# Edge network over 128 small graphs: small stages on two pairs of graphs at once, inputs packed on the host, GELU on two units

**Trace summary.** The page is one execution under the profiler, slowest core; times in us unless marked ns, Lnnn a source line. Parts: engine busy times, 40 slices in busy tenths (PEclk is TensorE's granted clock), DMA queues, the critical chain, the costliest instruction groups (busy, mean ns, idle before and its releaser), DMA issues.

```text
span 840.1 us, 32847 instructions
## 1 busy us (share of the span) xinstructions
PE 764.0 (91%) x10885; PEld 527.0 (63%) x10885; DVE 712.8 (85%) x1133; ACT 658.6 (78%) x1156; POOL 568.9 (68%) x1566
## 2 busy tenths in 40 slices
PE   2599999989999899998999999998999989999996
PEld 1367666656666566665666666665666656666654
DVE  8499998779998798886988878987888979988995
ACT  2299988769888788886877868878788869888884
POOL 5777776757777677765766757667577766767741
PEclk9999999989999999998999989999899999999998
DMA  2667766665676666675666656766566766666650
GB/s 58 172 159 182 173 174 155 155 174 143 164 178 157 152 177 165 153 173 136 159 172 152 162 138 167 173 156 159 145 163 160 186 154 157 173 166 167 170 136 11
DMA packets 217860, 130.72 MB, mean 156 GB/s; under 512 B 87281, under 2 KB 195185, under 8 KB 217713
## 3 DMA queue, kind: packets, MB, share of 16 engines
q1 hardware_dynamic: 217712, 128.70, 61.3%
HBM read 69.93 MB, written 58.72 MB: 153 GB/s over the span
## 4 chain that ended last, share of the span: by engine, by line
SPq 36%; DMA 23%; PE 22%; issue 12%; DVE 4%; POOL 1%; ACT 1%; DVEq 0%; POOLq 0%; ACTq 0%
DMA store_w<-rwT 18%; PE up L881 9%; SPq L295 8%; PE msg L899 7%; SPq L327 7%; SPq L328 6%; DMA lsta<-store_s 4%; SPq L339 3%; SPq L297 3%; SPq L334 3%; DVE z L728 2%; SPq L320 2%; PE p L841 1%; SPq L306 1%; PE p L862 1%
## 5 line engine op out<-in xcount | busy, mean ns | idle before, releaser
L728 DVE TENSOR_TENSOR z<-up,rwa 128x1024 f32<-128x1024 f32 x512 | 611.9, 1216 | 96.9 <-PE up L881 63.3
L605 ACT ACTIVATE g<-z 128x1024 f32<-128x1024 f32 x512 | 533.9, 1064 | 92.5 <-DVE z L728 87.2
L881 PE MATMUL up<-gmov,lsta 114*128 114x512 f32 x1024 | 363.3, 448 | 42.6 <-issue 21.0
L899 PE MATMUL msg<-g,wsel 128*32 128x128 f32 x8192 | 281.7, 279 | 0.0
L899 PEld LDWEIGHTS msg<-g,wsel 128*32 128x32 f32 x8192 | 211.6, 111 | 92.6 <-issue 61.7
L881 PEld LDWEIGHTS up<-gmov,lsta 114*128 114x128 f32 x1024 | 174.0, 207 | 88.8 <-issue 43.2
L449 POOL TENSOR_TENSOR nt<-y 128x64 f32<-128x64 f32 x192 | 57.3, 298 | 94.7 <-DVE y L688 84.6
L450 POOL TENSOR_TENSOR nt<-nt,ve 128x64 f32<-128x64 f32 x192 | 62.7, 327 | 15.0
L451 POOL TENSOR_TENSOR nt<-newton_c,nt 128x64 f32<-128x64 f32 x192 | 61.7, 322 | 15.0
L501 POOL TENSOR_TENSOR vpe<-mv,eps 128x1 f32<-128x1 f32 x64 | 12.1, 190 | 77.1 <-DVE mv L709 77.1
L549 ACT COPY xT<-p 128x128 f32<-128x128 f32 x64 | 17.1, 267 | 47.7 <-PE p L834 47.7
(11 more groups left out here) (110 smaller groups left out, 843.1 us busy)
## 6 DMA issues: line engine op xcount, KB each, us to landing
store_b<-ab_hl SPq DMA_DIRECT2D x128, 256.0 KB
gmov<-store_b SPq DMA_DIRECT2D x128, 256.0 KB, 4.0
gmov<-store_a SPq DMA_DIRECT2D x64, 256.0 KB, 4.5
store_a<-ab_hl SPq DMA_DIRECT2D x128, 64.0 KB
store_s<-s_hl SPq DMA_DIRECT2D x64, 128.0 KB, 2.9
lsta<-store_s SPq DMA_DIRECT2D x128, 64.0 KB
xin<-in_x SPq DMA_DIRECT2D x64, 64.0 KB, 2.9
store_w<-rwT SPq DMA_DIRECT2D x64, 64.0 KB, 4.1
```

The lines of the kernel that those rows point to most:

```text
L605: nc.scalar.activation(g[:, u % GELU_RING], z[:, u % GELU_RING], ACT.Gelu).then_inc(g_done, 1)
L728: nc.vector.tensor_tensor(z[:, u % GELU_RING], up[u % 2][:], r.unsqueeze(2).to_broadcast([128, TILES, D]), ALU.mult).then_inc(z_done, 1)
L881: last = nc.tensor.matmul(up[u % 2][:, 4 * par:4 * par + 4, :].rearrange("q t f -> q (t f)"), selector[:, h], gmov[k.ring(2)][0:K_ROWS, 2 ...
L899: last = nc.tensor.matmul(msg[k.ring(2)][32 * c:32 * c + 32, 0:D], ws[:, at0:at0 + 32], g[:, u % GELU_RING, tile, :], start=(u == 0 and tl ...
```

**Timings so far.**

- median of three runs: 844.41 us
- span of the profiled execution: 840.1 us
- TensorE (PE) busy: 764.0 us (91%)
- VectorE (DVE) busy: 712.8 us (85%)
- ScalarE (ACT) busy: 658.6 us (78%)
- GpSimd (POOL) busy: 568.9 us (68%)
- DMA of the kernel: 128.70 MB, 217712 packets, 61.3% of 16 engines' span
- chain that ended last: SP's queue 36%, DMA 23%, PE 22%, issue 12%, DVE 4%

**Task.**

```python
def _mlp(x, W1, b1, g, beta, W2, b2):
    h = x @ W1 + b1
    mu = jnp.mean(h, axis=-1, keepdims=True)
    var = jnp.var(h, axis=-1, keepdims=True)
    h = (h - mu) * jax.lax.rsqrt(var + LN_EPS) * g + beta
    h = jax.nn.gelu(h, approximate=False)
    return h @ W2 + b2
...
edge_feat = jnp.concatenate([ei, ej], axis=-1)
edge_out = _mlp(edge_feat, We1, be1, ge, bge, We2, be2)
w = adjacency * (1.0 - jnp.eye(n, dtype=slots.dtype))
messages = jnp.einsum('bij,bijd->bid', w, edge_out)
delta = _mlp(jnp.concatenate([slots, messages], axis=-1), Wn1, bn1, gn, bgn, Wn2, bn2)
return slots + delta
```

**Change tried.** Two pairs make a quad, and the small stages run once for a quad, on tiles twice as wide; the eight edge units of a pair stay as they are. The host packs x in four layouts (transposed, transposed in two orders, plain) and the edge weights into one input, so that the transposes of x and of the weights and the weights' trip through DRAM are gone. The first-layer products lose the third block (the node network's share of x, which is now a matmul of its own later). The products are stored once and repeated by the loads. The row sums of the weights come from a column of ones behind g. GELU takes two units in one instruction. gmov and lsta have one buffer for each pair of the quad, as before two in all. GpSimd's Newton iteration stays; the first quad's runs on VectorE. The core of the diff:

```diff
-UNITS = 8
+UNITS = 16
...
-GELU_RING = 8
-RING = 4
-BODY = 8
-FIRST, LAST = 4, 60
+Z_RING = 8
+X_RING = 4
+BODY = 4
+FIRST, LAST = 4, 28
...
+                if k.looped or k.c >= X_RING:
+                    sp.wait_ge(h_full, (k - X_RING).count())
+                    sp.wait_ge(xb_done, (k - X_RING).count())
+                sp.dma_start(xin[:, k.ring(X_RING)].rearrange("q a c -> q (a c)"), at(xw, k)).then_inc(x_in[k.ring(X_RING)], 16)
+            def store_products(k):
+                sp.wait_ge(lo_done, k.count())
+                sp.dma_start(at(store_ab, k).rearrange("a m l q f -> q (a m l) f"),
+                             ab_hl[:].bitcast(F32).rearrange("q a m l f -> q (a m l) f")).then_inc(ab_stored, 16)
...
+                if k.looped or k.c >= 1:
+                    sp.wait_ge(z_done, (k - 1).unit_count(8 * pair + 7))
+                if pair == 0:
+                    sp.wait_ge(ab_stored, k.count(16))
...
+                src = at(store_ab, k)[pair, 1].rearrange("l (jl ph) f -> (l jl) ph f", ph=4)
+                sp.dma_start(gv[K_B:K_A].rearrange("q ph (t f) -> q ph t f", t=4),
+                             src.unsqueeze(2).to_broadcast([64, 4, 4, D])).then_inc(g_in[pair], 16)
+                src = at(store_ab, k)[pair, 0].rearrange("l (r p) f -> (l r) (p f)", p=8)
                 sp.dma_start(gv[K_A:K_S].rearrange("q (h par) x -> q h (par x)", h=2),
+                             src.unsqueeze(1).to_broadcast([32, 2, 8 * D])).then_inc(g_in[pair], 16)
...
+            def load_s(k, pair):
+                if pair == 0:
+                    sp.wait_ge(s_stored, k.count(16))
+                lv = lsta[pair][:].bitcast(F32)
+                sv = at(store_s, k)[pair].rearrange("c (par i) j -> c par (i j)", par=2)
+                for par in range(2):
+                    sp.dma_start(lv[K_S:K_S + 16, par],
+                                 sv[:, par].rearrange("c (tl x) -> c tl x", tl=4)).then_inc(l_in[pair], 16)
...
+                    load_x(k + 2)
+                if k.exists():
+                    load_g(k, 1)
+                    load_s(k, 1)
...
+                    store_std(k + 1)
+                    store_rT(k + 1)
+                    load_r(k + 1)
+                    load_g(k + 1, 0)
+                    load_s(k + 1, 0)
+                if (k + 2).exists():
+                    store_products(k + 2)
...
+                w = xin[:, k.ring(X_RING), :, XW:XW + 64]
+                nc.gpsimd.tensor_tensor(wsel[k.ring(2)][:, :, 0:4].rearrange("q (a t) p -> q a t p", a=2),
+                                        w.unsqueeze(3).to_broadcast([128, 2, 64, 4]),
+                                        mask.unsqueeze(1).to_broadcast([128, 2, 64, 4]), ALU.mult).then_inc(wsel_done, 1)
...
+                nc.gpsimd.tensor_tensor(vb[:], v_r[:].unsqueeze(1).to_broadcast([128, 2, D]),
+                                        ms[:, :, D:D + 1].to_broadcast([128, 2, D]), ALU.mult).then_inc(pool_vb, 1)
...
-                nc.scalar.activation(g[:, u % GELU_RING], z[:, u % GELU_RING], ACT.Gelu).then_inc(g_done, 1)
...
+            def edge_gelu(k, b):
+                act.wait_ge(z_done, k.unit_count(2 * b + 1))
+                s = 2 * b % Z_RING
+                nc.scalar.activation(g[:, s:s + 2, :, 0:D].rearrange("q s t f -> q (s t) f"),
+                                     z[:, s:s + 2].rearrange("q s t f -> q (s t) f"), ACT.Gelu).then_inc(g_done, 1)
...
+            def first_newton():
+                dve.wait_ge(y_done, 1)
+                for n, c in enumerate(NEWTON_C):
+                    link(nc.vector.scalar_tensor_tensor(out=nt[:, 0], in0=y[:], scalar=-1.0, in1=y[:],
+                                                        op0=ALU.mult, op1=ALU.mult))
+                    link(nc.vector.tensor_tensor(nt[:, 1], nt[:, 0], ve[:], ALU.mult))
+                    if n < 2:
+                        link(nc.vector.scalar_tensor_tensor(out=y[:], in0=nt[:, 1], scalar=3 * c * c, in1=y[:],
+                                                            op0=ALU.add, op1=ALU.mult))
+                    else:
+                        for a in range(2):
+                            last = nc.vector.scalar_tensor_tensor(
+                                out=r[:, :, a],
+                                in0=nt[:, 1, a].rearrange("q (jl h) -> q jl h", h=2), scalar=3 * c * c,
+                                in1=y[:, a].rearrange("q (jl h) -> q jl h", h=2), op0=ALU.add, op1=ALU.mult)
+                        last.then_inc(r_done, 1)
...
-            def transpose_x(k, free=None):
-                pe.wait_ge(x_in[k.ring(RING)], k.count4(16))
-                if free:
-                    pe.wait_ge(*free)
-                nc.tensor.transpose(p1[:, 0:128], xin[:, k.ring(RING), :], ident[:]).then_inc(xT_full, 1)
...
+            def feature_products(k):
+                pe.wait_ge(x_in[k.ring(X_RING)], k.count4(16))
+                xT = xin[:, k.ring(X_RING), :, XT:XT + 128]
+                nc.tensor.matmul(p1[:, 0:256], w1c[:, 0], xT, start=True, stop=True)
+                nc.tensor.matmul(p1[:, 256:512], w1c[:, 1], xT, start=True, stop=True).then_inc(abT_full, 1)
+            def node_products(k):
+                for a in range(2):
+                    nc.tensor.matmul(p0[:, 256 * a:256 * a + D], xin[:, k.ring(X_RING), a, XA:XA + 128], w_ab[:, 0],
+                                     start=True, stop=True)
+                    last = nc.tensor.matmul(p0[:, 256 * a + D:256 * a + 2 * D], xin[:, k.ring(X_RING), a, XB:XB + 128],
+                                            w_ab[:, 1], start=True, stop=True)
+                last.then_inc(ab_full, 1)
...
+            def transpose_r(k):
                 pe.wait_ge(r_done, k.count())
...
+                nc.tensor.transpose(p0[:, 0:128], r[:].rearrange("q jl a h -> q (jl a h)"), ident).then_inc(rT_full, 1)
...
+                for u in (2 * b, 2 * b + 1):
+                    tq = u % 4
+                    for tl0 in range(2):
+                        for c in range(4):
+                            tile = 4 * (c // 2) + 2 * (c % 2) + tl0
+                            at0 = SLOT * (TILES * u + tile) - 16 * tl0 - 4 * tq
+                            last = nc.tensor.matmul(msg[pair][32 * c:32 * c + 32, 0:D + 1], ws[:, at0:at0 + 32],
+                                                    g[:, u % Z_RING, tile, 0:D + 1], start=(u % 8 == 0 and tl0 == 0),
+                                                    stop=(u % 8 == 7 and tl0 == 1))
...
+                    nc.tensor.matmul(o, mT[:, a], wc[:], start=True, stop=False)
+                    last = nc.tensor.matmul(o, xin[:, k.ring(X_RING), a, XT:XT + 128], w_h[:], start=False, stop=True)
...
+    nodes = x.reshape(QUADS, 2, 128, D)
+    edges = adj.reshape(QUADS, 2, 2, 4, 4, 4, 32, 2).transpose(0, 5, 6, 1, 7, 4, 2, 3).reshape(QUADS, 128, 2, 64)
+    xT = nodes.transpose(0, 3, 1, 2)
+    xA = xT.reshape(QUADS, D, 2, 8, 16).transpose(0, 1, 2, 4, 3).reshape(xT.shape)
+    xB = xT.reshape(QUADS, D, 2, 2, 32, 2).transpose(0, 1, 2, 4, 5, 3).reshape(xT.shape)
+    xw = np.concatenate([xT, xA, xB, nodes.transpose(0, 2, 1, 3), edges], axis=3)
```

More of the change, by code:

```diff
@@ L62, in __add__ @@
     def __add__(self, d):
-        return Pair(self.c + d, self.turn, self.looped)
+        return Quad(self.c + d, self.turn, self.looped)
     def __sub__(self, d):
@@ L91, in unit_count, with batch_count, build @@
         return self.turn * (BODY * UNITS) + self.c * UNITS + u + 1
+    def batch_count(self, b):
+        return self.turn * (BODY * UNITS // 2) + self.c * (UNITS // 2) + b + 1
 def schedule(engine, iteration):
     for c in range(FIRST):
-        iteration(Pair(c))
+        iteration(Quad(c))
     with engine.Fori(0, (LAST - FIRST) // BODY) as turn:
         for c in range(BODY):
[L100 to L105, removed]
+            iteration(Quad(FIRST + c, turn, True))
+    for c in range(LAST, QUADS + 2):
+        iteration(Quad(c))
+def build(nc, xw, w1_in, w2_in, const_in, select_in, out):
     ctx = ExitStack()
@@ L133, in build @@
-        rows = sb("rows", [128, 5, D])
-        be1_r, ge_r, bge_r, bn1_r, bn2_r = (rows[:, n, :] for n in range(5))
-        cols = sb("cols", [128, 4])
+        store_ab = dram("store_ab", (QUADS, 2, 2, 2, 128, D))
+        store_s = dram("store_s", (QUADS, 2, 4, 128, N))
+        store_r = dram("store_r", (QUADS, 4, 128, 32))
+        w1 = sb("w1", [128, W1_COLS])
+        w2 = sb("w2", [128, W2_COLS])
+        const = sb("const", [128, CONST_COLS])
+        select = sb("select", [128, 16 * N])
@@ new lines, in build @@
+        ident = const[:, C_ID:C_ID + 128]
+        mask = const[:, C_MASK:C_MASK + 256].rearrange("q (t p) -> q t p", p=4)
+        ones_a = const[:, C_ONES:C_ONES + N]
+        ones_b = const[:, C_ONES + N:C_ONES + 2 * N]
+        rowmask = const[:, C_ROWS:C_ROWS + 16].rearrange("q (m t) -> q m t", m=4)
+        be1_r, ge_r, bge_r = (w1[:, o:o + D] for o in (BE1_R, GE_R, BGE_R))
```

(208 more changed lines are left out.)

750 lines of the change are left out of this document (254 added, 496 removed).

**Estimate beforehand.** With SyncE's queue off the path, TensorE coupled to VectorE was taken as the bound: 64 pairs of 11.3 us give 723 us, plus some 45 us start and tail, 768 us in all, range 732 to 808 us.

**After the run.** New time over old: 1.0251, so slower.

The changed kernel took 863.36 us, median of four runs (863.06 to 868.21); the kernel before took 844.10 us beside it. The ratio is 1.0251, 95% interval 1.0186 to 1.0315.

The account below looks back on a forecast made before the run.

Parts of the forecast that it names:

- TensorE comes to about 10.6 us for a pair, plus 6% of mutual waiting: TensorE, in order and coupled to VectorE by two buffers: 10.6 us work, with about 6% mutual waiting 11.3 us a pair.
- The work was to fall by 0.8 us a pair: TensorE's savings per pair: transpose of x 0.33 us, half the 1/deviations' transpose 0.17 us, fewer small groups 0.2 to 0.3 us.
- The transposes: On TensorE, per pair: the transpose of x goes, 0.33 us, and half of that of the 1/deviations, 0.17 us.
- the halved number of these groups: On TensorE, half as many small groups that wait and fill the pipeline: estimated gain 0.2 to 0.3 us a pair.
- Start and tail some 45 us, a little more than now: Time outside the 64 steady pairs: some 45 us, slightly more than before since a quad fills and drains longer.
- The queue of SyncE goes off the path: SyncE's queue: 14 DMAs a quad instead of 15 a pair, one store wait instead of two, about 7 us a pair.
- A pair takes 12.3 us now, and the queue sets it: Kernel before, steady part: SyncE's queue sets the pace, one turn 12.3 us, 4.0 us of it waiting for a store.
- The danger that was named: Quad's doubled chain misses its slots, exposing a 4.0 us store per quad: 128 us, about 896 us; slower by over 1%: 0.05.

**Why the prediction was wrong.**

**The main cause.** The change does save work, but it puts TensorE's small stages into pieces twice as large at four fixed places of each quad, and VectorE, with two units buffered, runs dry behind each of them: 0.92, 1.75, 0.37 and 0.53 us before units 6, 8, 12 and 14 (medians). The longest piece, 2.2 us behind a weighted sum of 1.1 us, stands at the middle of the quad, and there a second obstacle stands right behind it: the loads for the second pair are queued behind 1.1 MB of other transfers and land 11.4 us after VectorE's last scaling of the quad before, which frees their buffers. VectorE's wait for TensorE rose from 63.3 to 149.7 us; that exceeds the 29.8 us of waiting for loads and the 32.4 us of work that VectorE was spared (712.8 to 680.4 us busy). With TensorE's stages moved one unit later and those loads issued first, and nothing else touched, the kernel took 796.15 us instead of 863.36; with the stages moved alone 878.81, with the loads moved alone 856.07. So each obstacle hid the other. Where the stages were moved alone, TensorE's granted clock also fell, from 0.966 to 0.944, behind its waits for the late loads; products that take 0.60 us at full clock took 1.06 us there. How much of the 15 us that this run lost is the clock is not separated.

**The step that failed: "TensorE comes to about 10.6 us for a pair, plus 6% of mutual waiting", 11.3 us.** Measured were 12.3 us (a quad takes 24.6, median of the steady part with the loop's turns left aside), and both terms were too small. In one quad of 24.5 us TensorE is busy 10.60 + 11.83 = 22.4 us, 11.2 us for a pair: 0.6 us more work than forecast. The rest, 1.1 us, is waiting, where 0.7 was forecast. The work was to fall by 0.8 us a pair; TensorE's busy time fell from 764.0 to 754.3 us, 0.15 us a pair (to 738.6 us, 0.4 us a pair, with both obstacles moved). The transposes went as forecast (the one of x, 21.0 us in all, is gone; the one of the 1/deviations went from 22.1 to 10.8 us), and what took their time back no run shows. The waiting can be placed: it stands exactly behind the four pieces of small work. The prediction booked the halved number of these groups as a gain of 0.2 to 0.3 us and did not ask how long one group is against the 1.2 us that one buffered unit lasts.

With both obstacles moved, a quad takes 22.6 us, 11.3 us for a pair as forecast, but that is luck: TensorE is busy 22.44 of 22.60 us in one such quad, so 0.6 us too little work was made good by 0.7 us too much waiting.

**"Start and tail some 45 us, a little more than now": too small by about 31 us.** Of the 95 us between 768 and 863, 1.0 us in each of 64 pairs makes 64; the rest is here. By the prediction's own 12.3 us a pair, 844 us before leave 57 us for start and tail, not less than 45. The sum has no term for the turns of the loop: at each of five turns TensorE stands idle 2.9 to 4.0 us with no wait that the profile shows, and the quads there take 27.2 to 28.6 us instead of 24.6. In the kernel with both obstacles moved, the five turns (3.2 to 3.5 us idle each, and a slower quad behind each) make up most of the 28 us between 768 and 796.

**"The queue of SyncE goes off the path": right for the issuing, wrong for the transfers.** The chain that ended last went through SyncE's issues for 36% before and 2% after. But the prediction counted DMAs (15 per pair, then 14 per quad) and issue time, and took the data as free. (Half of 12.3 us is 6.2, not 7; nothing hangs on it.) In the first 11.4 us of one quad the 16 DMA engines were 88% busy at 206 GB/s, in the rest 41% busy at 89 GB/s: the mean of 56.5% said nothing of the burst that holds the next tiles. Issued ahead of the store and the load of x, the same loads landed 6.9 us after the last scaling instead of 11.4; 1.8 of these 4.5 us is that they were issued sooner (0.16 instead of 2.01 us after it), the rest is what no longer lay ahead of them. The Trainium skill, DMA: Bandwidth & Descriptors, section "Queues, rings and completion order", states that each DMA engine consumes its descriptors in ring order. The runs fit that. By themselves the late loads cost little, 7 us; they count because they take away what a remedy of the bursts gives.

**"A pair takes 12.3 us now, and the queue sets it": too much was put down to the queue.** The 12.3 us came from one stretch. Over the whole trace most finished pairs follow each other at 11.3 to 13.2 us, with one of 16 to 18 us each eight pairs, at the loop's turn. VectorE waits 1.81 us in two pairs (median), nearly all where the loads arrive; so freeing the queue could bring some 0.9 us a pair, not a turn that was half as long.

**The danger that was named** (the doubled chain no longer fits its slots, and a store is exposed in each quad, 896 us) was near in kind: transfers can bound the quad, but the loads of gmov and lsta, not the store of the 1/deviations, whose wait on VectorE is gone. It was given too small a chance.

**The GELU on two units is not the main part of it.** With one unit per instruction again the kernel took 858.17 us, within the uncertainty of the change itself, though ScalarE was busy 619.6 us instead of 572.5. The wait before unit 6 fell by 0.4 us there, but the one before unit 8 rose by 0.26; whether more is left of it where the loads are not late was not run.

On TensorE's busy share, the Trainium skill, Perfetto Trace Analysis, section "Identifying the Most-Contended Engine", warns that matmul busy time is a bad measure of how close a kernel is to its limit. The runs agree: TensorE was "busy" 754.3 us in 861.3 us and 738.6 us in 794.3 us, for the same matmuls.

**What to carry to other kernels.**

When small stages are batched, compare the length of one batch on the in-order engine with what the consumer has buffered: here a weighted sum of 1.1 us, a piece of 2.2 us and the next product of 0.7 us, 4.0 us together, against two units of 1.2 us. Count transfers in bytes ahead of the one that is awaited, in the order of issue, and put first the loads that the next stage starts with. If one remedy makes a kernel slower or does nothing, look whether a second bound ends at the same moment, and whether the granted clock fell: here two moves worth +15 and -7 us alone were worth -67 us together.

**What the runs showed of the hardware that was not expected.**

Once per turn of the loop, in the kernel before (each 8 pairs, six times) as in the changed one (each 4 quads, five times), TensorE stands still for some 3 to 4 us and the profile finds nothing that it waited for; in the changed kernel for instance:

```profile
443.90 1.86 PE L741 MATMUL up<-gmov,lsta 114*128 114x512 f32 x4 [3.34 <-issue]
```

That it comes with the loop's turn is read from the spacing of the long quads; what happens there was not tried. These stops sum to 20.5 us before and 17.7 us in the changed kernel, so they are no part of the difference. Behind this one the granted clock was at the lower level, 0.50 from 444.2 to 447.6, as it was behind TensorE's 2.04 us of waiting in the run with the stages moved alone.
